# Expert tiles interleaved on TensorE, with the first weight read at a step of 8 elements

**Trace summary.** How to read it: one execution, slowest core, us unless ns; L and a number is a source line. 1 busy time by engine, 2 the same in 40 slices (tenths; PEclk the granted TensorE clock), 3 DMA queues, 4 the chain that set the end, 5 groups by cost and what they waited for, 6 DMA issues and landing times. The chain is left out here.

```text
span 1177.5 us, 23286 instructions
## 1 busy us (share of the span) xinstructions
PE 1079.2 (92%) x8070; PEld 1018.1 (86%) x8070; DVE 917.7 (78%) x2228; ACT 615.8 (52%) x1218; POOL 243.6 (21%) x264
## 2 busy tenths in 40 slices
PE   8999999999999999996499999999999999999958
PEld 7899999999999999986488888888888888888948
DVE  6887877777777766666388888888888888888658
ACT  3444444343444434442277766677766677766424
POOL 1011101111111110112113222233222233222270
PEclk9999999999999999998699999999999999999979
DMA  3211111111111100016655556555565555556556
GB/s 95 81 55 55 60 50 41 51 55 45 40 39 37 41 28 28 28 41 151 171 188 195 192 218 222 189 190 190 200 223 216 189 186 195 193 217 221 164 200 229
DMA packets 81282, 153.32 MB, mean 130 GB/s; under 512 B 13884, under 2 KB 58046, under 8 KB 76224
## 3 DMA queue, kind: packets, MB, share of 16 engines
q1 hardware_dynamic: 74400, 135.65, 34.4%
q0 software_dynamic: 6816, 16.83, 4.0%
HBM read 123.81 MB, written 30.45 MB: 131 GB/s over the span
## 5 line engine op out<-in xcount | busy, mean ns | idle before, releaser
L1069 ACT ACTIVATE mid<-ps_h,b1s 128x256 f32<-128x256 f32 x312 | 127.4, 492 | 166.0 <-PE ps_h L41 166.0
L1034 POOL DMA_INDIRECT expert_rows<-esb,eidx x78 | 76.5, 980 | 395.5 <-DVE esb L1186 373.7
L520 ACT ACTIVATE scores<-scores,negm 128x512 f32<-128x512 f32 (+2 forms) x144 | 98.8, 687 | 79.8 <-DVE negm L794 79.8
L788 DVE CUSTOM_DVE_ANT_0 scores<-ps_s,causal 128x512 f32<-128x512 f32 (+2 forms) x144 | 92.9, 645 | 37.9 <-PE ps_s L41 27.1
L473 POOL DMA_INDIRECT routed_rows<-trow,slot x64 | 63.0, 984 | 239.8 <-DVE slot L872 211.8
L1174 DVE TENSOR_TENSOR midTl<-mid,midTh 128x512 fp32r<-128x512 f32 x156 | 108.0, 692 | 5.4
L1152 DVE TENSOR_TENSOR w10l<-scores,w10h 128x1024 fp32r<-128x1024 f32 x40 | 80.9, 2025 | 31.5 <-ACT w10h L1049 31.5
L39 PE MATMUL ps_h<-xrTh,w10h 128*128 128x256 f32 x320 | 92.6, 289 | 13.6 <-ACT mid L1069 12.2
L39 PE MATMUL ps_e<-w20h,midTh 128*128 128x256 f32 x320 | 93.9, 294 | 9.4 <-DVE midTl L1174 9.4
L39 PE MATMUL ps_h<-xrTh,w11h 128*128 128x256 f32 x304 | 88.0, 289 | 12.0 <-ACT mid L1069 12.0
L39 PE MATMUL ps_e<-w21h,midTh 128*128 128x256 f32 x304 | 89.5, 294 | 9.2 <-DVE midTl L1174 9.2
(11 more groups left out here) (236 smaller groups left out, 3748.1 us busy)
## 6 DMA issues: line engine op xcount, KB each, us to landing
scores<-in_L_ffn_W_dram SPq DMA_DIRECT2D x40, 1024.0 KB, 6.8
w1r<-in_L_ffn_W_dram SPq DMA_DIRECT2D x19, 1024.0 KB, 5.1
w2r<-in_L_ffn_W_dram SPq DMA_DIRECT2D x19, 1024.0 KB, 7.1
xr<-routed_rows SPq DMA_DIRECT2D x39, 257.0 KB, 2.8
yt<-expert_rows SPq DMA_DIRECT2D x16, 512.0 KB, 6.0
b2s<-in_L_ffn_b_dram SPq DMA_DIRECT2D x39, 128.0 KB, 3.0
xn<-in_L_attn_x_dram SPq DMA_DIRECT2D x16, 256.0 KB, 2.9
xres<-in_L_attn_x_dram SPq DMA_DIRECT2D x32, 128.0 KB, 2.7
```

What stands on the lines that cost most here:

```text
L520: nc.scalar.activation(p, p, ACT.Exp, bias=negm[:, i:i + 1], scale=SCALE, accum_out=lsum[:, i, c:c + 1]).then_inc(exp_done, 1)
L788: dve.tensor_tensor_reduce(scores[:, g % NS, 0:w], ps_s[g % 2][:, 0:w], mask, 1.0, NEG, ALU.add, ALU.max, mxs[:, i, c:c + 1]).then_inc(sco ...
L1034: pool.indirect_dma_start(yk, bass.IndirectOffsetOnAxis(ap=eidx[p][:, s:s + 1], axis=0), esb[p][:, s, :], None, bounds_check=K2 * S - 1, o ...
L1069: r = nc.scalar.activation(mid[:, h, :], ps_h[q % 2][:, k * TS:(k + 1) * TS], ACT.Relu, bias=b1s[p][:, h:h + 1])
```

**Timings so far.**

| what | value |
|---|---|
| median of 3 executions | 1175.13 us (1174.59 to 1175.27) |
| the profiled execution, its span | 1177.5 us |
| TensorE busy in 660 to 760 us | 91.65 of 100 us |
| VectorE busy in 660 to 760 us | 88.12 of 100 us |
| ScalarE busy in 660 to 760 us | 69.80 of 100 us |
| granted TensorE clock in 660 to 760 us | 1.00 |

**Task.**

```python
t = (layernorm(x) @ W_in + b_in)                  # 4096 x 256
probs = softmax(t @ W_gate + b_gate)              # 8 experts, top 2 kept
mid = relu(einsum('nd,edh->neh', t, W1) + b1)     # W1: 8 x 256 x 1024
eout = einsum('neh,ehd->ned', mid, W2) + b2       # W2: 8 x 1024 x 256
out = einsum('ne,ned->nd', route, eout) @ W_out + b_out
```

**Change tried.** TensorE puts back parts of tile t-1, and later of tile t, between the hidden parts of tile t. The first weight is split in the order in which it was loaded, and the hidden matmuls read it with a step of 8 elements. The transposed rows get a second buffer, the second weight is split in two pieces in place of four, the biases have their own semaphores and later loads, and the unused third hidden bank is dropped.

```diff
-            w1 = [[sb(f"w1{p}{k}", [P, DC, HC, P], F32R) for k in "hl"] for p in range(2)]
+            w1 = [[sb(f"w1{p}{k}", [P, DC, F], F32R) for k in "hl"] for p in range(2)]
-            xrT = [sb(f"xrT{k}", [P, DC, TS], F32R) for k in "hl"]
+            xrT = [[sb(f"xrT{p}{k}", [P, DC, TS], F32R) for k in "hl"] for p in range(2)]
...
-                    nc.scalar.copy(w1[p][0][:, c].rearrange("q h m -> q m h"),
-                                   w1r[p][:, c, :].rearrange("q (m h) -> q m h", h=HC)).then_inc(w1_hi, 1)
+                    nc.scalar.copy(w1[p][0][:, c, :], w1r[p][:, c, :]).then_inc(w1_hi, 1)
...
+                def hidden(t, p, q, first):
+
+                    if not first or q >= 2:
+                        pe.wait_ge(relu_done, t * HQ + (q - 1))
+                    if q == 0:
+                        pe.wait_ge(xt_lo, t + 1)
+                        pe.wait_ge(w1_lo, DC * (t + 1))
+                    for k in range(2):
+                        h = 2 * q + k
+                        for c in range(DC):
+                            last = mm3(pe, ps_h[q % 2][:, k * TS:(k + 1) * TS],
+                                       [w[:, c, :].rearrange("q (m h) -> q m h", h=HC)[:, :, h] for w in w1[p]],
+                                       [x_[:, c, :] for x_ in xrT[p]], c == 0, c == DC - 1)
+                    last.then_inc(hid_full, 1)
+
+                def back(t, p, q, head):
+
+                    pe.wait_ge(mid_lo, t * HQ + (q + 1))
+                    if q == 0:
+                        if not head:
+                            pe.wait_ge(e_out, t - 1)
+                    if q % 2 == 0:
+                        pe.wait_ge(w2_lo, 2 * t + (q // 2 + 1))
+                    for h in (2 * q, 2 * q + 1):
+                        for s in range(2):
+                            last = mm3(pe, ps_e[p][s][:, 0:D], [m[:, h, s * P:(s + 1) * P] for m in midT],
+                                       [w[:, h, :] for w in w2[p]], h == 0, h == HC - 1)
+                    if q == HQ - 1:
+                        last.then_inc(e_full, 1)
+
                 def tile(t, p, first, head, last_tile):
+
                     for q in range(HQ):
...
+                        hidden(t, p, q, first)
+                        if q >= 2:
+                            back(t, p, q - 2, head or first)
+                        elif not first:
+                            back(t - 1, 1 - p, q + 2, False)
+                        if q == 1 and not last_tile:
+                            rows(t + 1, 1 - p, False)
...
-                    dve.tensor_tensor(w1[p][1][:, c].rearrange("q h m -> q m h"),
-                                      w1r[p][:, c, :].rearrange("q (m h) -> q m h", h=HC),
-                                      f32(w1[p][0][:, c]).rearrange("q h m -> q m h"),
+                    dve.tensor_tensor(w1[p][1][:, c, :], w1r[p][:, c, :], f32(w1[p][0][:, c, :]),
                                       ALU.subtract).then_inc(w1_lo, 1)
```

More of the change, by code:

```diff
@@ L928, in build_kernel @@
             ps_x = ctx.enter_context(nc.psum_tensor("ps_x", [P, CH], F32))
-            NHB = 3
+            NHB = 2
             ps_h = [ctx.enter_context(nc.psum_tensor(f"ps_h{k}", [P, CH], F32)) for k in range(NHB)]
@@ L949, in build_kernel @@
             in_x = [sem(f"in_x{p}") for p in range(2)]
-            in_b = [sem(f"in_b{p}") for p in range(2)]
+            in_b1 = [sem(f"in_b1{p}") for p in range(2)]
+            in_b2 = [sem(f"in_b2{p}") for p in range(2)]
             xt_full = sem("xt_full")
@@ L961, in build_kernel @@
             mid_lo = sem("mid_lo")
-            h1_done = sem("h1_done")
             e_full = sem("e_full")
@@ L983, in _, with expert_of, load_b1, load_b2 @@
             def _(sp):
-                def load(t, p, head):
+                def expert_of(t):
+                    return sp.snap(sp.value_load(tile_expert[0:1, bass.ds(t, 1)], min_val=0, max_val=E - 1))
+                def load_b1(e, p):
+                    sp.dma_start(b1s[p][:], b1[bass.ds(e, 1), :].rearrange("a (q c) -> q (a c)", c=HC))\
+                      .then_inc(in_b1[p], 16)
+                def load_b2(e, p):
+                    sp.dma_start(b2s[p][:], b2[bass.ds(e, 1), :].partition_broadcast(P).rearrange(
+                        "q a n -> q (a n)")).then_inc(in_b2[p], 16)
+                def load(t, p, head, biases):
                     r = sp.snap(sp.value_load(tile_row[0:1, bass.ds(t, 1)], min_val=0, max_val=E * REGION))
-                    e = sp.snap(sp.value_load(tile_expert[0:1, bass.ds(t, 1)], min_val=0, max_val=E - 1))
+                    e = expert_of(t)
+                    if biases:
+                        e1, e2 = expert_of(t - 1), expert_of(t - 2)
                     if not head:
@@ L989, in load @@
                         q1 = sp.snap(DC * (t - 1))
-                        q2 = sp.snap(HQ * (t - 1))
+                        q2 = sp.snap(2 * (t - 1))
+                        if biases:
+                            relus = sp.snap(HQ * (t - 2))
+                            outs = sp.snap(t - 3)
                         sp.wait_ge(xt_full, done)
@@ L1002, in load @@
                       .then_inc(in_w2[p], 16)
[L1003 to L1008, removed]
-                sp.dma_start(xr[0][:], xs[0:TS, :].rearrange("(a q) d -> q a d", q=P)).then_inc(in_x[0], 16)
[L1012 to L1015, removed]
+                    if biases:
+                        sp.wait_ge(relu_done, relus)
+                        load_b1(e1, 1 - p)
+                        sp.wait_ge(e_out, outs)
+                        load_b2(e2, p)
+                sp.dma_start(xr[0][:], xs[0:TS, :].rearrange("(a q) d -> q a d", q=P)).then_inc(in_x[0], 16)
+                first_e = [expert_of(t) for t in range(3)]
+                load_b1(first_e[0], 0)
+                load(1, 1, True, False)
+                load_b1(first_e[1], 1)
+                load_b2(first_e[0], 0)
+                load(2, 0, False, False)
+                load(3, 1, False, False)
+                sp.wait_ge(relu_done, HQ)
+                load_b1(first_e[2], 0)
+                load_b2(first_e[1], 1)
+                over_tiles(sp, lambda t, p: load(t, p, False, True), 4)
+                last_e = [expert_of(t) for t in (NTILES - 2, NTILES - 1)]
+                sp.wait_ge(relu_done, HQ * (NTILES - 2))
+                load_b1(last_e[1], (NTILES - 1) % 2)
+                sp.wait_ge(e_out, NTILES - 3)
+                load_b2(last_e[0], (NTILES - 2) % 2)
+                sp.wait_ge(e_out, NTILES - 2)
+                load_b2(last_e[1], (NTILES - 1) % 2)
                 sp.dma_start(wor[:], W_out.rearrange("(c p) n -> p c n", p=P)).then_inc(wo_in, 16)
@@ L1042, in _ @@
                     pool.wait_ge(e_stored[p], 32 * ((NTILES - p + 1) // 2))
+            HH = HC // 2
             @block.scalar
@@ L1048, in split_w1 @@
                         act.wait_ge(in_w1[p], 16 * (half(t) + 1))
-                    nc.scalar.copy(w1[p][0][:, c].rearrange("q h m -> q m h"),
-                                   w1r[p][:, c, :].rearrange("q (m h) -> q m h", h=HC)).then_inc(w1_hi, 1)
-                def split_w2(t, p, q):
-                    if q == 0:
-                        act.wait_ge(in_w2[p], 16 * (half(t) + 1))
-                    nc.scalar.copy(w2[p][0][:, 2 * q:2 * q + 2, :], w2r[p][:, 2 * q:2 * q + 2, :]).then_inc(w2_hi, 1)
@@ L1057, in rows_hi @@
-                def rows_hi(t):
-                    act.wait_ge(xt_full, t + 1)
-                    nc.scalar.copy(xrT[0][:], ps_x[:].rearrange("q (c n) -> q c n", c=DC)).then_inc(xt_hi, 1)
-                def tile(t, p, last):
[L1063 to L1073, removed]
-                    if not last:
-                        rows_hi(t + 1)
-                        for q in range(HQ):
-                            split_w2(t + 1, 1 - p, q)
+                    nc.scalar.copy(w1[p][0][:, c, :], w1r[p][:, c, :]).then_inc(w1_hi, 1)
@@ new lines, in split_w2, with rows_hi, relu @@
+                def split_w2(t, p, k):
+                    if k == 0:
+                        act.wait_ge(in_w2[p], 16 * (half(t) + 1))
+                    at = slice(k * HH, (k + 1) * HH)
+                    nc.scalar.copy(w2[p][0][:, at, :], w2r[p][:, at, :]).then_inc(w2_hi, 1)
+                def rows_hi(t, p):
+                    act.wait_ge(xt_full, t + 1)
+                    nc.scalar.copy(xrT[p][0][:], ps_x[:].rearrange("q (c n) -> q c n", c=DC)).then_inc(xt_hi, 1)
+                def relu(t, p, q):
+                    if q == 0:
+                        act.wait_ge(in_b1[p], 16 * (half(t) + 1))
+                    act.wait_ge(hid_full, t * HQ + (q + 1))
+                    for k in range(2):
+                        h = 2 * q + k
+                        r = nc.scalar.activation(mid[:, h, :], ps_h[q % 2][:, k * TS:(k + 1) * TS], ACT.Relu,
+                                                 bias=b1s[p][:, h:h + 1])
```

(79 more changed lines are left out.)

**After the run.** Change in run time: +23.6%.

The changed kernel takes 1452.02 us (median, 1448.71 to 1455.81) against 1175.2 us: 1.2355 times as long, with a 95% interval of 1.2329 to 1.2381. The profiled execution has a span of 1447.8 us.

The account below looks back on a forecast made before the run. The prediction took TensorE to set the pace in the expert stage: 1175 us, less 57 for filled stops, plus 155 for stepped weight loads, gives 1273 us, with a range from 1112 to 1325 us.

Parts of the forecast that it names:

- the right side: Whole kernel: slower than 1175 us, given a chance of 0.58, against faster 0.40 and the same 0.02.
- its reason for slower: Hidden matmuls, expert stage: 48 of 96 a tile load weights with a step of 8 elements, adding 155 us.
- first step: Expert stage: TensorE sets the pace and stops twice inside a tile, losing 1.46 us of 13.7 us.
- The new order fills both stops, 57 us off the path: TensorE, expert stage: back half between next hidden parts fills waits for relu and middle's low half; 39 tiles x 1.46 us.
- The contiguous split does not end the tile, so nothing is counted: First weight's split: 682 ns without a step against 2029 frees VectorE and ScalarE, but neither ends the tile; no gain counted.
- The stepped read has little room to grow unseen, 0.083 us a load, 155 us: TensorE's hidden matmuls: 0.65 ns more per stepped element, estimated from VectorE, for 128 elements; 39 x 48 loads.
- The way to the other side: TensorE weight loads: stepped as fast as contiguous, or hidden behind the running matmul; about 1118 us; faster had chance 0.40.

**Why the prediction was wrong.**

The prediction named the right side and missed the range: 1273 us in 1112 to 1325, against 1452.02 us. The side was right, but not by the way given: the loss came from a wait that the prediction does not name, while the step, its reason for slower, was worth about 10 us in the kernel as changed (11 by the ratios, 7 by the medians). Its first step, that TensorE sets the pace of a tile, held for the kernel before and not for the changed one.

**The main cause is a ring of loads that the new order closed:** a chain of waits that comes back to its start once a tile. In the changed kernel the biases are loaded after the next weights, and all of these loads wait until GpSimd has stored an earlier tile's result. The result itself now leaves VectorE in the third quarter of the next tile. From bias to relu, through VectorE to the result, the store, the index copy, the issue and the landing takes 20.12 us in the tile followed, and a tile takes 20.3 us on average, against 13.5 before. With only the rows' load, which waits for the index copy, moved behind the weights and biases, the kernel took 1345.5 us. With the reads made contiguous instead, it still took 1445.24 us. With contiguous reads and only the bias loads moved ahead, it took 1323.14 us, and the first weight's load became the one waited for: the place of the biases is a part of the cause, and the wait of the weights behind the late store is the rest. (The runs with the first weight left in its loaded order and read contiguously take other hidden units than the bias and the second weight expect; they show times, and are not kernels to use.)

**"The new order fills both stops, 57 us off the path": failed as stated.** It counted the stops that the order takes away and not the waits that it makes. Put in with its new place of the loads, but with the old split and reads, the order took 1543.29 us against 1178.8 for the kernel before. In the changed kernel TensorE's stop for the middle's low half is gone, but the one for the relu grew from 0.8 to 1.9 us a tile. The gain is real only where the loads do not wait: with the rows loaded last and contiguous reads, a tile took 12.2 us and the kernel 1136.71 us against 1177.8. That is 41 us; the stage gained 51 us between its first and last result and lost 8 at its start.

**"The contiguous split does not end the tile, so nothing is counted": wrong here.** VectorE's splits lie on the ring. With the new order and contiguous reads, the kernel took 1543.29 us with the old split and 1445.24 us with the short one, 98 us less.

**"The stepped read has little room to grow unseen, 0.083 us a load, 155 us": right in kind, too small in size, and not what the change paid.** Stepped matmuls follow one another every 0.24 us in place of 0.12. That is 0.12 us a load, half as much again as the 0.083 us carried over from VectorE, whose step is another one (128 elements). Part of the gap lies there already: the split fell from 2029 to 1219 ns, which is 0.79 ns a stepped element, where the prediction had worked out at least 0.65. What the step costs depends on what else limits: 165 us when it and the short split alone were put into the kernel before (1342.89 against 1177.8), where 1.46 us a tile of stops absorbed a part; 209 us where order and loads let TensorE run almost without gaps (rows loaded last, 1345.5 us with the step against 1136.71 without); and about 10 us in the change as made, since the ring was longer than TensorE's work. The prediction added terms; these limits go by the longest, not by the sum. So the sum misses even without the ring: the change with its rows loaded last took 1345.5 us, above the range, and no less than the step alone in the old order, since the slower matmuls had already filled the stops that the new order was to fill.

On the price of a step the Trainium skill ("SBUF — State Buffer", section "Door 1: The DMA port swizzle") puts lines of SBUF at 16 bytes and says that each access that crosses to a new line pays a penalty. A step of 8 float32 elements is 32 bytes, so by that figure each element lies on a line of its own. The trace agrees with a penalty: 0.24 us against 0.12 between matmuls, 339 ns against 192 in the records of the load. No run here tried a step that stays within a line.

**The way to the other side, stepped loads as fast as contiguous ones, did not come.** TensorE could not hide the difference behind a matmul of 256 columns.

What could have been seen beforehand was in the whole diff: the wait for the index copy stands ahead of every load, and the bias loads came behind the weights for a tile whose first relu is near. In the trace before, a bias was issued at 832.56 us for a relu at 845.90, 13.3 us ahead; in the changed kernel at 913.00 for 919.77.

**What to carry to other kernels.**

When an order of work is changed, follow each load from what frees its buffer to its first use, through every engine that works in program order: a ring that comes back to its start once a tile sets a least length of a tile, which faster work off the ring cannot shorten and slower work on it lengthens. Compare such lengths and take the longest; a cost that lies off it is nearly free until the longest is mended, and then it comes back. Keep small loads that are needed soon ahead of large ones, and do not let an early load wait behind a late buffer.

**What the runs showed of the hardware.**

At a granted clock near 1.00, a weight load with a step of 8 float32 elements halved the rate of a chain of 256-column matmuls (0.12 to 0.24 us apart). The penalty of 0.12 us for 128 elements, 0.94 ns each, is more than the 0.79 ns that a stepped element cost VectorE in its split (2029 against 1219 ns for 1024 elements, at a step of 128 elements).

TensorE's granted clock fell after a stop in the changed kernel. The engine stood still for 2.04 us before 900.54 us. The clock was 1.00 in the stretch up to 900.5 and 0.50 from 903.5 to 905.5 us, which is the 1.2 GHz level, and 0.99 in the next stretch (in each line the third number from the end is the granted clock):

```profile
903.50:905.50 2.00, 2.00 (x11) 2.00 (x10) 2.00 (x3) 1.75 (x4) 0.00 (x0) 0.50 0.00 0
905.50:910.00 4.50, 4.50 (x28) 4.50 (x27) 3.08 (x7) 1.12 (x4) 1.52 (x2) 0.99 0.03 11
```

At the lower level (0.50 from 902.5 to 903.5 us too) contiguous matmuls are 0.21 us apart, but stepped ones keep their 0.24 us:

```profile
902.87 0.44 PE L39 MATMUL ps_h<-xrT1h,w11h 128*128 128x256 f32 x1
903.11 0.44 PE L40 MATMUL ps_h<-xrT1l,w11h 128*128 128x256 f32 x1
...
904.02 0.42 PE L41 MATMUL ps_e<-w21h,midTl 128*128 128x256 f32 x1
904.23 0.42 PE L39 MATMUL ps_e<-w21h,midTh 128*128 128x256 f32 x1
```

The distance of the stepped pairs thus did not follow the granted clock here; what binds it was not tested. The lower clock did not lengthen this turn of the ring, as TensorE's hidden part and its relu were done 0.86 us before VectorE came to them.

A load of 4 KB issued behind the rows and two loads of 1 MB on the same queue took 6.8 us to land, against 1.6 us with nothing ahead of it.
